# Layer 0 of the last four batches as a 2x2 block product with seven block products

**Profiler page.** One profiled execution on the slowest core, in us unless ns is written; L12 is line 12 of the kernel. 1 busy time (PEld: TensorE's weight loads), 2 busy tenths in 40 slices (PEclk: granted clock), 3 DMA queues, 4 the chain that ended last, 5 costly groups with the idle time before them and its releaser, 6 DMA issues.

```text
span 630.7 us, 10021 instructions
## 1 busy us (share of the span) xinstructions
PE 622.4 (99%) x3912; PEld 563.1 (89%) x3912; DVE 409.1 (65%) x628; ACT 330.8 (52%) x430; POOL 7.2 (1%) x15
## 2 busy tenths in 40 slices
PE   8999999999999999999999999999999999999996
PEld 6988888888888888899999999999999999999996
DVE  4761422242143454998878878979979979969752
ACT  5441121112013443876686686677776766866551
POOL 2200000000000000000000000000000000000000
PEclk9999999999999999999999999999999999999999
DMA  8622382253216974996876876786786786576411
GB/s 343 259 68 100 107 328 67 68 193 108 68 67 201 313 227 165 384 363 245 324 240 201 312 236 214 300 235 208 297 250 211 299 237 218 177 223 207 130 68 68
DMA packets 49809, 131.25 MB, mean 208 GB/s; under 512 B 5730, under 2 KB 23138, under 8 KB 48738
## 3 DMA queue, kind: packets, MB, share of 16 engines
q1 hardware_dynamic: 45442, 122.75, 57.4%
q10 hardware_dynamic: 4320, 7.87, 3.3%
HBM read 105.43 MB, written 25.17 MB: 207 GB/s over the span
## 4 chain that ended last, share of the span: by engine, by line
PE 91%; DMA 4%; DVE 2%; SPq 1%; issue 1%; ACT 1%; POOL 0%; ACTq 0%
PE sums L340 91%; DMA w_raw<-in_w 2%; DMA in<-x 1%; SPq L213 1%; SPq L210 1%; DVE in L700 0%; SPq L207 0%; PE sums L430 0%; DVE w_lo L694 0%; ACT stage L617 0%; SPq L219 0%; ACT w_hi L534 0%; DVE x_stage L769 0%; DVE gated L746 0%; DVE gated L756 0%
## 5 line engine op out<-in xcount | busy, mean ns | idle before, releaser
L340 PE MATMUL sums<-in,hi_ring 128*128 128x256 f32 (+1 forms) x1536 | 261.5, 319 | 0.3 <-DMA in<-x 0.3
L340 PEld LDWEIGHTS sums<-in,hi_ring 128*128 128x128 f32 x1536 | 219.9, 191 | 17.3 <-DMA in<-x 0.5
L795 DVE TENSOR_TENSOR lo_ring<-raw,hi_ring 128x1024 fp32r<-128x1024 f32 x128 | 156.2, 1221 | 20.3 <-ACT hi_ring L583 19.7
L583 ACT ACTIVATE hi_ring<-raw 128x1024 fp32r<-128x1024 f32 x128 | 135.0, 1054 | 25.8 <-DVE raw L783 17.6
L340 PE MATMUL sums<-in,lo_ring 128*128 128x256 f32 x1024 | 143.2, 283 | 0.0
L340 PEld LDWEIGHTS sums<-in,lo_ring 128*128 128x128 f32 x1024 | 135.9, 191 | 5.0
L340 PE MATMUL sums<-in,w_hi 128*128 128x512 f32 x512 | 136.2, 398 | 0.8 <-ACT w_hi L534 0.5
L340 PEld LDWEIGHTS sums<-in,w_hi 128*128 128x128 f32 x512 | 92.9, 188 | 18.6 <-DVE in L700 1.1
L769 DVE TENSOR_TENSOR x_stage<-sums,x_stage 128x512 fp32r<-128x512 f32 x32 | 22.0, 691 | 118.1 <-ACT x_stage L562 118.1
L783 DVE TENSOR_TENSOR raw<-raw,w_full 128x1024 f32<-128x1024 f32 x64 | 78.1, 1221 | 26.0 <-ACT raw L572 25.5
L562 ACT ACTIVATE x_stage<-sums 128x512 fp32r<-128x512 f32 x32 | 19.1, 598 | 140.9 <-PE sums L340 134.6
(11 more groups left out here) (76 smaller groups left out, 276.0 us busy)
## 6 DMA issues: line engine op xcount, KB each, us to landing
raw<-in_mask SPq DMA_DIRECT2D x64, 512.0 KB, 4.8
raw<-in_w SPq DMA_DIRECT2D x64, 512.0 KB, 4.1
x<-x_stage SPq DMA_DIRECT2D x64, 256.0 KB, 2.7
in<-x SPq DMA_DIRECT2D x8, 2048.0 KB, 8.7
raw_x<-in_x SPq DMA_DIRECT2D x16, 512.0 KB, 6.5
out<-stage ACTq DMA_DIRECT2D x30, 256.0 KB, 4.3
w_raw<-in_w SPq DMA_DIRECT2D x8, 512.0 KB, 11.5
w_full<-in_w SPq DMA_DIRECT2D x8, 512.0 KB, 4.4
```

The lines of the kernel that those rows point to most:

```text
L340: mm = pe.matmul(o, w, v, start=first and n == 0, stop=last and n == len(parts) - 1, skip_group_check=True)
L583: act.activation(hi_ring[:, q % RING, :, :], raw[:, q % RAW_RING, :, :], ACT.Copy).then_inc(hi_ready, 1)
L795: dve.tensor_tensor(lo_ring[:, q % RING, :, :].rearrange(flat), raw[:, q % RAW_RING, :, :].rearrange(flat), hi_ring[:, q % RING, :, :].bit ...
```

**Starting point.**

- median of 3 runs: 632.14 us (631.97 to 632.18)
- the profiled execution: its own time, its span: 632.46 us, 630.7 us
- granted TensorE clock, mean: 0.998
- TensorE matmul busy: 622.4 us, 99%
- weight load busy: 563.1 us, 89%
- VectorE busy: 409.1 us, 65%
- ScalarE busy: 330.8 us, 52%
- HBM read, written: 105.43 MB, 25.17 MB
- layer-0 matmuls in the page (`w_hi` x512, `w_lo` x256): 136.2 us + 70.7 us busy
- share of the chain that ended last on TensorE: 91%

**Computes.**

```python
# layer 0
logits = x @ Wr.T + 5.0 * one_hot(lang)                 # 8 experts, top 2, softmax -> gates
x = x + x @ W0.T + 2.0 * sum_e gates_e * (x @ A_e.T) @ B_e.T   # rank 16 each
# layer 1: the mask (1024 x 1024 integers for each batch) becomes a sign
x = x + x @ W1.T + b + coeff * (x @ sign)
# layer 2: one of 8 weight matrices for each batch
x = x + x @ W2[id].T
# layer 3: one of 8 adapters of rank 16 for each batch
x = x + 16.0 / 16.0 * (x @ B3[id].T) @ A3[id].T
```

**Change tried.** The duos 2 and 3 (the last four batches) form the two column blocks of one product. Output tiles and input tiles are each cut in halves, near (0 to 3) and far (4 to 7). Seven block products replace eight (the Winograd form of Strassen's scheme). Each is 4 output tiles by 4 input tiles on 512 columns, 12 matmuls for each output tile. Four sums of weight blocks are made on VectorE in four steps while duos 0 and 1 run, split, stored in DRAM and loaded over the weights that are no longer needed. Four sums of input blocks are made in place on VectorE. The partial results are kept in `part`, and added by VectorE. The gate products of duo 3 stand alone between the second and the third block product. No layer-1 tile stands beside layer 0 any more; W1 and the first eight masks are loaded during the last block products. The diagonal of W1 moves to GpSimd.

```diff
+SUMS_AT = [(0, 3), (1, 0), (1, 2), (1, 4)]
...
+    w_sums = nc.dram_tensor("w_sums", [4, P, 2, HALF, HALF * P], F32, kind="Internal").ap()
...
+            def load_sum_tiles(m):
+                if m == 0:
+                    sp.wait_ge(awr_lo_ready, 1)
+                    sp.wait_ge(b0_lo_ready, 1)
+                else:
+                    sp.wait_ge(sum_ready, m)
+                for h in range(2):
+                    sp.dma_start(sum_raw[:, 2 * h:2 * h + 2, :].rearrange("p a c -> p (a c)"),
+                                 w0[m + HALF * h]).then_inc(sum_landed, 16)
+            def store_sums(m):
+                sp.wait_ge(sum_lo_ready, m + 1)
+                for h, tile in enumerate((sum_hi, sum_lo)):
+                    sp.dma_start(w_sums[:, :, h, m, :].rearrange("s p c -> p s c"),
+                                 tile[:, :, :].bitcast(F32)).then_inc(sum_stored, 16)
+            def load_w_sum(s, rows, cols):
+                for h, w in enumerate((w0_hi, w0_lo)):
+                    sp.dma_start(w[:, rows, cols, :].rearrange("p o k c -> p o (k c)").bitcast(F32),
+                                 w_sums[s, :, h, :, :]).then_inc(w_sum_landed[s], 16)
+            def load_x_quarters():
+                sp.wait_ge(sum_ready, len(SUMS_AT))
+                for c in range(2):
+                    sp.dma_start(near_x[:, c, :], x[QUAD, c]).then_inc(near_x_landed, 16)
+                sp.wait_ge(sum_stored, 32 * len(SUMS_AT))
+                for c in range(2):
+                    sp.dma_start(far_x[:, c, :], x[QUAD, 2 + c]).then_inc(far_x_landed, 16)
...
+            def load_w1(i):
+                sp.wait_ge(product_done, 5 * HALF)
+                sp.dma_start(w1_full(i).rearrange(flat), w1[i]).then_inc(w1_landed[i], 16)
             def load_tile(q, expert):
                 layer, t, i = TILES[q]
                 slot = q % RAW_RING
                 if q < RAW_RING:
-                    if q > 0:
-                        sp.wait_ge(l0_done, OT * (DUOS - 1) + q)
-                    sp.dma_start(w1_full[:, q, :, :].rearrange(flat), w1[q]).then_inc(w1_landed[q], 16)
+                    sp.wait_ge(product_done, HALF * (4 if q < HALF else 6))
...
-                    if n == 1 and i == 0:
-                        load_in1(0)
-                    if n == DUOS - 1:
-                        if i + 1 < OT:
-                            load_tile(i + 1, None)
-                        if 1 <= i <= 3:
-                            load_tile(RAW_RING + i - 1, None)
+                    if (n, i) in SUMS_AT:
+                        made += 1
+                        if made < len(SUMS_AT):
+                            load_sum_tiles(made)
+                        store_sums(made - 1)
+                    if (n, i) == SUMS_AT[-1]:
+                        for c in range(QUARTERS):
+                            load_x(QUAD + 1, c)
+                    if (n, i) == (QUAD - 1, 6):
+                        load_x_quarters()
+            near, far = slice(0, HALF), slice(HALF, OT)
+            sp.wait_ge(l0_done, OT * QUAD)
+            load_w_sum(1, far, near)
+            sp.wait_ge(product_done, HALF)
+            load_w_sum(2, near, near)
+            for i in range(HALF):
+                store_x1(QUAD, i)
+            sp.wait_ge(product_done, 2 * HALF)
+            load_w_sum(0, near, far)
+            load_in1(0)
+            sp.wait_ge(product_done, 4 * HALF)
+            load_w_sum(3, near, near)
+            store_x1(QUAD, HALF)
+            load_tile(0, None)
+            load_tile(1, None)
+            store_x1(QUAD, HALF + 1)
+            load_tile(2, None)
+            load_tile(3, None)
+            store_x1(QUAD, HALF + 2)
+            for i in range(HALF):
+                load_w1(i)
+            store_x1(QUAD, HALF + 3)
+            for i in range(HALF, OT):
+                load_w1(i)
+            for q in range(HALF, RAW_RING):
+                load_tile(q, None)
+            for i in range(OT):
+                store_x1(QUAD + 1, i)
             load_in1(1)
...
+            def quarter_product(b, rows, cols, j, place, first):
+                for k in range(HALF):
+                    w = w0_hi[:, rows.start + j, cols.start + k, :]
+                    product(bank[b], [(w, in0[place // 2][:, place % 2, 0, k, :]), (w, in0[place // 2][:, place % 2, 1, k, :])],
+                            first and k == 0, False)
+                product(bank[b], [(w0_lo[:, rows.start + j, cols.start + k, :], in0[place // 2][:, place % 2, 0, k, :])
+                                  for k in range(HALF)], False, True, product_done)
+            def quad():
+                near, far = slice(0, HALF), slice(HALF, OT)
+                pe.wait_ge(x_lo_ready, QUARTERS * (QUAD + 1))
+                for j in range(HALF):
+                    free_bank(QUAD, j)
+                    quarter_product(j, near, near, j, 0, True)
+                for j in range(HALF):
+                    pe.wait_ge(first_copied, j + 1)
+                    quarter_product(j, near, far, j, 1, False)
+                    up0(QUAD, j)
+                down(QUAD + 1)
+                pe.wait_ge(w_sum_landed[1], 32)
+                pe.wait_ge(x_sum_lo_ready, SECOND + 1)
+                for j in range(HALF):
+                    pe.wait_ge(x1_lo_ready, OT * QUAD + j + 1)
+                    quarter_product(j, far, near, j, 0, True)
+                pe.wait_ge(w_sum_landed[2], 32)
+                pe.wait_ge(x_sum_lo_ready, THIRD + 1)
+                for j in range(HALF):
+                    pe.wait_ge(part_read, j + 1)
+                    quarter_product(j, near, near, j, 1, True)
+                pe.wait_ge(x_sum_lo_ready, FOURTH + 1)
+                for j in range(HALF):
+                    pe.wait_ge(part_read, HALF + j + 1)
+                    quarter_product(j, far, far, j, 2, False)
+                    up0(QUAD, HALF + j)
+                turn(QUAD + 1)
+                pe.wait_ge(w_sum_landed[0], 32)
+                pe.wait_ge(x_sum_lo_ready, FIRST + 1)
+                for j in range(HALF):
+                    pe.wait_ge(x1_sum_ready, j + 1)
+                    quarter_product(j, near, far, j, 0, True)
+                pe.wait_ge(w_sum_landed[3], 32)
+                for j in range(HALF):
+                    pe.wait_ge(part_read, 2 * HALF + j + 1)
+                    quarter_product(j, near, near, j, 3, False)
+                    up0(QUAD + 1, j)
+                for j in range(HALF):
+                    if j > 0:
+                        pe.wait_ge(x1_sum_ready, HALF + j)
+                    up0(QUAD + 1, HALF + j, last_bank(j), True)
...
+            for n in range(QUAD):
                 for i in range(4 if n == 0 else 0, OT):
-                    if i in (4, 5) and n + 1 < DUOS:
+                    if i in (4, 5):
                         base0_beside_down(n, i, i - 4)
                     else:
                         base0(n, i)
                     up0(n, i)
-                    if n == DUOS - 1 and i >= LEAD:
-                        layer1(i - LEAD, 0, i - LEAD)
-                if n + 1 < DUOS:
-                    turn(n + 1)
+                turn(n + 1)
+            quad()
             for q, (layer, t, i) in enumerate(TILES):
-                if q < OT - LEAD:
-                    continue
...
+            for c in range(QUARTERS):
+                split_x(QUAD + 1, c)
+            for j in range(HALF):
+                copy_first(j)
+            split_x_sum(SECOND)
+            for i in range(HALF):
+                evacuate0(QUAD, i)
+            split_x_sum(THIRD)
+            copy_down(QUAD + 1)
+            gap_exp(QUAD + 1)
+            split_x_sum(FOURTH)
+            split_x_sum(FIRST)
+            for j in range(HALF):
+                evacuate_sum(QUAD, HALF + j)
+                if j > 0:
+                    sign(j - 1)
+            split_gated(QUAD + 1)
+            sign(3)
+            for q in range(RING):
+                split_tile(q)
+            for j in range(HALF):
+                evacuate_sum(QUAD + 1, j)
+                sign(RING + j)
+            for j in range(HALF):
+                evacuate_sum(QUAD + 1, HALF + j)
...
+            def add_sums(m):
+                dve.wait_ge(sum_landed, 32 * (m + 1))
+                dve.wait_ge(sum_diag, 2 * (m + 1))
+                if m > 0:
+                    dve.wait_ge(sum_stored, 32 * m)
+                q11, q12, q21, q22 = (sum_raw[:, s, :] for s in range(4))
+                s1, s2, s3, s4 = (sum_full[:, s, :] for s in range(4))
+                dve.tensor_tensor(s1, q21, q22, ALU.add).then_inc(sum_step, 1)
+                dve.tensor_tensor(s3, q11, q21, ALU.subtract).then_inc(sum_step, 1)
+                dve.wait_ge(sum_step, 3 * m + 1)
+                dve.tensor_tensor(s2, s1, q11, ALU.subtract).then_inc(sum_step, 1)
+                dve.wait_ge(sum_step, 3 * m + 3)
```

(169 more changed lines are left out.)

128 lines of the change are left out of this document (80 added, 48 removed).

**After the run.** New time over old: 1.0039, so close to no change.

| | before | after |
|---|---|---|
| median | 632.28 us (6 runs, 631.97 to 633.41) | 634.92 us (6 runs, 634.63 to 635.34) |
| span of the profiled execution | 630.7 us | 633.2 us |
| mean granted clock | 0.998 | 0.993 |
| TensorE matmuls, busy us | 3912, 622.4 | 3864, 614.0 |
| HBM read, written | 105.43 MB, 25.17 MB | 120.11 MB, 33.55 MB |

The changed kernel is slower: ratio 1.0039, 95% interval 1.0026 to 1.0052, or 2.6 us. The prediction was 622.9 us (620.8 to 628.0). The 48 matmuls are gone, and TensorE is busy 8.4 us less, yet the span is 2.5 us longer.

A forecast was written before the change was run, and what follows sets the result against it. The prediction took TensorE to bound the kernel where the change acts. From 632.1 us it took 11.1 for the matmuls, added 0.9 for gate products and 1 for waits: 622.9 us, range 620.8 to 628.0 us.

The forecast's parts named there:

- The saving of 48 matmuls: TensorE, layer 0: one block product of eight goes, 48 matmuls of 512 columns at 0.232 us each, saving 11.1 us.
- the gate products of duo 3 alone: TensorE: standing alone they take 7.7 us, between the others they cost 6.8 us, so 0.9 us comes back.
- The weight sums and input sums hidden on VectorE: VectorE has room, idle 107.7 us between 30 and 220 us; input sums and first split take 12 us, behind 32 us.
- The later splits and additions each have a block product of 11 us to hide behind.: VectorE, later block products of layer 0: each split and addition is covered by 11 us of TensorE work.
- I allow 1 us for short waits between banks and for the start of layer 1.: TensorE: 1 us added for bank waits and layer 1's start, including masks 8 and later queued behind stores and a load.
- The loads of W1 and eight masks: Loads before layer 1: they have some 35 us of TensorE work ahead of layer 1.
- Masks 8 and later behind the last stores and a 2 MB input load: DMA queue at the start of layer 1: these masks now stand behind both, counted within the 1 us allowance.
- The way to the other side: In-order VectorE: late weight sums or masks cost 11 us over three hand-overs, layer 1's start 2; 635 us, slower chance 0.07.

**Why the prediction was wrong.**

The main cause of the slower time is the hand-over from layer 0 to layer 1. Seven block products in place of eight save TensorE some 11 us. But the last eight output tiles of layer 0 then come to VectorE, ScalarE and the two slots of the buffer `x1_stage` faster than these pass them on. The first evacuation of layer 1 stands behind them in VectorE's program order, and the mask that is wanted next stands behind their stores in the DMA queue. TensorE lost about 14 us there. Four edits of the hand-over took this away: four stage slots, the W1 sum (VectorE's addition of a layer-1 tile's sign matrix and W1) between the addition and the split of an output tile, the masks of tiles 8 to 10 asked for earlier, and W1 asked for earlier. With them the same seven block products took 621.04 us, 11.8 us less than the kernel before.

- **The saving of 48 matmuls, put at 11.1 us, and the gate products of duo 3 alone, put at 0.9 us back.** The two together should have brought 10.2 us. From the first matmul of duo 2 to tile 4 of layer 1 the kernel before took 117.6 us (131.78 to 249.34), and the one with the four edits 106.4 us (131.88 to 238.26), so 11.2 us were saved. The 0.9 us back did not come. The 0.232 us for a matmul had been read from a stretch that begins right after a wait; in a steady stream 24 of them start in 5.44 us (80.73 to 86.17 us in the kernel before), 0.227 us each. By that the 48 matmuls are worth 10.9 us, and the gate products cost 57.3 - 0.4 - 216 x 0.227 = 7.9 us between the others, against 7.5 us alone. The term was small, and its sign wrong. TensorE's timeline of the kernel before has tile 4 at:

```profile
249.34 1.98 PE L340 MATMUL sums<-in,hi_ring 128*128 128x512 f32 x8
```

- **The weight sums and input sums hidden on VectorE.** Right. TensorE had no wait between 132 and 226.5 us, through all seven block products, though VectorE was busy for 40.5 of the 68 us from 132 to 200.
- **"The later splits and additions each have a block product of 11 us to hide behind."** This is the step that failed. It counted work for each product, and not the rate at which tiles arrive, nor what follows in program order. In the seventh product a tile is done every 3.4 us, and VectorE's step was 3.73 us, made up of about: add 0.7, wait 0.7 for ScalarE's high part, split 0.7, wait 0.5 for the sign, W1 sum 1.2 us. It also began late. The first W1 tile was asked for at 202.5 us, behind a store, and landed at 207.9, and the W1 sum that waited for it stood ahead of the additions; so the first of the eight tiles, done on TensorE at 214.5 us, was added at 220.7 only. With the four edits that delay was 3.3 us in place of 6.3. The last four output tiles have only their three adapter matmuls left, which take 0.7 us a tile, so they come faster still. Even without the W1 sums between them, eight tiles took 20 us through two slots, whose cycle holds ScalarE's copy, the split, two DMA issues and 2.8 us of landing.
- **"I allow 1 us for short waits between banks and for the start of layer 1."** This is the term that was mis-sized, and the late masks 8 and later were meant to be in it. In place of 1 us TensorE lost 14.1: tile 11 of the stream, the first of layer 2, started at 271.96 us, and at 257.82 in the kernel with four edits, where nothing waits. The parts that the trace shows: 2.2 us before the last adapter products, 6.7 us before tile 3, 1.8 us because the matmuls of tile 3 then ran 3.78 us in place of 2.00, and 1.9 us before tile 7; the other 1.5 us are shorter gaps and slower starts.
- **The loads of W1 and eight masks "have some 35 us of TensorE work ahead of layer 1".** It was less: W1 was asked for 27 us ahead of layer 1's start, and masks 4 to 7 were asked for 19 us ahead. TensorE never waited for them, but VectorE waited 2.8 us for the first W1 tile, ahead of its first W1 sum.
- **Masks 8 and later behind the last stores and a 2 MB input load.** The prediction saw this and gave it a part of its 1 us. The mask of tile 8 was asked for at 247.2 us, behind both, and landed at 255.5; VectorE, which works in program order, could not evacuate tile 4 before it. Asked for early, with nothing else changed, the masks gave 3.1 us (631.82 us). The mask took 8.3 us to land, where the median of all 64 was 4.4. The Trainium skill, in "DMA: Bandwidth & Descriptors", section "Queues, rings and completion order", says that each DMA engine takes the descriptors of a ring in their order; the trace agrees, as the 2 MB load asked for at 245.4 us landed at 254.2, and the mask behind it 1.3 us later.
- **The way to the other side, 635 us, at a chance of 0.07.** It named late landings that hold up what stands behind them in VectorE's program order, which did happen. That its time was so close is luck: it put 11 us on three hand-overs between block products, where TensorE lost nothing, and 2 us on the start of layer 1, where it lost 14.1. Its chance was too low: the order of work in the diff allowed the hand-over to be counted.

The limits lie side by side, and single edits show little. With four slots alone the kernel took 633.05 us, with the W1 sums of tiles 4 to 7 moved into layer 1 634.03 us, and with the masks early 631.82 us. Four slots and the changed place of the W1 sum together took 629.76 us: the wait before tile 3 fell to 0.8 us, and the one for the mask grew to 5.0 us. With everything but the slots it took 629.48 us, with a wait of 5.2 us before tile 3. Each time the next limit stood a few microseconds behind. So neither the slots nor the early loads are the cause alone: without the early loads 8.7 us of the gain are missing, without the slots 8.4 us. The added traffic of 23 MB was in all of these runs, the fastest too, so its volume is not the cause; the place of loads in the queue is a part of it. How much the earlier W1 alone gives, and the changed place of the W1 sum alone, was not tried.

**What to carry to other kernels.**

Work taken from the bounding engine is a gain only if what follows it is ready that much earlier: at the seam to the next stage, write down for each engine, in program order, the step for each tile beside the rate at which tiles arrive, and the cycle of each buffer with its store. An in-order engine that evacuates two stages must have the first evacuation of the new stage within the reach of its banks, and a load that is wanted next must not be queued behind stores that wait for that engine. Where several such limits lie close together, one edit at a time shows almost nothing, and a run with all of them says whether the gain was there.

**What the runs showed of the hardware.**

TensorE can pay for a wait a second time. After the wait of 6.7 us the granted clock was 0.64 of full speed in the next 5 us, which is a mean of time at the lower and at the upper of its two levels (1.2 and 2.4 GHz), and eight matmuls that otherwise took 2.00 us took 3.78. After waits of 5.0 and 5.2 us in two other runs they took 3.67 us each. After shorter waits the length did not decide: with four slots alone a wait of 2.1 us before tile 3 was followed by a granted clock of 0.50, the lower level, from 242 to 245 us, and the eight matmuls took 3.3 us, while after 2.9 us of waiting before tile 7 of the same run they took 2.1. The table is the changed kernel's, by stretch (the stretch and its length in us, TensorE busy and instructions, granted clock, DMA share, GB/s).

```profile
235.00:240.00 5.00, 3.31 (x21) 1.00 0.53 176
240.00:245.00 5.00, 0.01 (x1) 0.68 0.67 226
245.00:250.00 5.00, 5.00 (x18) 0.64 1.02 319
250.00:255.00 5.00, 5.00 (x30) 1.00 0.94 395
```

The Trainium skill, in "TensorE: Matmul & The Clock Gate", part 1 on the clock gate, says that the clock has just these two levels and that activity brings back the upper one; the trace agrees, with 3.78 us against 2.00 and full clock again from 250 us on. A hand-over can so be dearer than its idle time, here by 1.8 us on top of 6.7.
